# Row comparisons of the small tables: broadcast ids in SBUF against row numbers in PSUM, several chunks an instruction, and a second chunk on ScalarE for every other table

**Profile.** The page is one execution under the profiler, slowest core; times in us unless marked ns, Lnnn a source line. Parts: engine busy times, 40 slices in busy tenths (PEclk is TensorE's granted clock), DMA queues, the critical chain, the costliest instruction groups (busy, mean ns, idle before and its releaser), DMA issues.

```text
span 117.1 us, 3397 instructions
## 1 busy us (share of the span) xinstructions
PE 90.3 (77%) x1470; PEld 73.3 (63%) x1470; DVE 49.6 (42%) x117; ACT 47.3 (40%) x87; POOL 76.2 (65%) x75
## 2 busy tenths in 40 slices
PE   5928999993918999999703089499949997957993
PEld 2306888872807868887502067399639996855890
DVE  4089899999475399300060000423007303004230
ACT  5027868996656479512041031035203412402212
POOL 3777877878877778777767767767767765000000
PEclk9996799999999999999995558999999999999999
DMA  1899999999999981111211222212212222000000
GB/s 47 217 254 276 256 254 257 262 246 250 256 246 266 242 235 35 43 46 50 71 46 46 66 49 55 64 50 55 62 46 66 52 50 62 6 6 6 0 0 1
DMA packets 6631, 13.46 MB, mean 115 GB/s; under 512 B 2132, under 2 KB 2644, under 8 KB 6617
## 3 DMA queue, kind: packets, MB, share of 16 engines
q1 hardware_dynamic: 4440, 8.80, 30.7%
q0 software_dynamic: 2176, 4.46, 14.7%
HBM read 13.25 MB, written 0.00 MB: 113 GB/s over the span
## 4 chain that ended last, share of the span: by engine, by line
POOL 62%; issue 19%; PE 10%; DMA 4%; DVE 1%; POOLq 1%; ACT 1%
POOL rows L248 62%; PE bank_ps L540 3%; PE h_ps L527 2%; DMA rows<-tbl,index 2%; PE gram_ps L492 2%; DMA index<-ids_pt 2%; POOLq L120 1%; PE bank_ps L549 1%; PE bank_ps L505 1%; PE bank_ps L476 1%; DVE z L409 1%; ACT h L302 0%; DVE z L410 0%; DVE pairs L425 0%; ACT y L308 0%
## 5 line engine op out<-in xcount | busy, mean ns | idle before, releaser
L248 POOL DMA_INDIRECT rows<-tbl,index x68 | 75.4, 1109 | 21.7 <-issue 20.4
L393 DVE TENSOR_SCALAR onehot<-ids_bc,row_id 125x512 fp32r<-125x512 int32 x63 | 25.8, 478 | 9.8 <-DMA ids_bc<-ids_small 3.9
L277 ACT ACTIVATE T<-bank_ps 128x512 f32<-128x512 f32 (+1 forms) x20 | 11.2, 568 | 32.4 <-PE bank_ps L476 32.3
L476 PE MATMUL bank_ps<-ident,rows 128*128 128x128 f32 x68 | 11.9, 297 | 15.3 <-DMA rows<-tbl,index 13.6
L459 PE MATMUL bank_ps<-onehot,hi 125*128 125x512 f32 x72 | 19.8, 420 | 2.7 <-DVE onehot L393 2.7
L409 DVE STREAM_TRANSPOSE z<-gram_ps 128x416 f32<-128x416 f32 x4 | 2.5, 616 | 41.2 <-PE gram_ps L492 41.2
L476 PEld LDWEIGHTS bank_ps<-ident,rows 128*128 128x128 f32 x68 | 8.3, 150 | 18.2 <-DMA rows<-tbl,index 15.9
L463 PE MATMUL bank_ps<-onehot,lo 125*128 125x512 f32 x72 | 18.4, 399 | 0.0
L459 PEld LDWEIGHTS bank_ps<-onehot,hi 125*128 125x128 f32 x72 | 13.5, 197 | 6.2 <-ACT hi L264 3.6
L492 PE MATMUL gram_ps<-T 128*27 128x27 f32 x1024 | 13.0, 197 | 5.3 <-issue 4.6
L463 PEld LDWEIGHTS bank_ps<-onehot,lo 125*128 125x128 f32 x72 | 14.1, 196 | 3.1
(11 more groups left out here) (32 smaller groups left out, 45.8 us busy)
## 6 DMA issues: line engine op xcount, KB each, us to landing
raw<-tbl SPq DMA_DIRECT2D x9, 448.0 KB
ids_bc<-ids_small SPq DMA_DIRECT2D x9, 256.0 KB, 8.4
rows<-tbl,index POOLq DMA_INDIRECT x68, 3.5
w1z<-W SPq DMA_DIRECT2D x1, 702.0 KB
w<-W SPq DMA_DIRECT2D x1, 512.0 KB
raw<-tbl SPq DMA_DIRECT2D x9, 52.0 KB
dense_sb<-dense_t SPq DMA_DIRECT2D x1, 256.0 KB, 8.3
w1d<-W SPq DMA_DIRECT2D x1, 256.0 KB
```

Source lines behind the costliest of these rows:

```text
L248: nc.gpsimd.indirect_dma_start(out=rows[:, t, s - 1, :], out_offset=None, in_=tables[n], in_offset=bass.IndirectOffsetOnAxis(ap=index[:, t ...
L277: nc.scalar.activation(slot_columns(t, slots), bank_ps[:, r % RING, 0:len(slots) * P].rearrange("d (s b e) -> d s b e", b=P // 2, e=2), AC ...
L393: nc.vector.tensor_scalar(onehot[0:n, j % 2, c, :], ids_bc[0:n, j, :], row_id[0:n, c:c + 1], None, ALU.is_equal).then_inc(onehot_ready, 1)
L476: last = nc.tensor.transpose(bank_ps[:, r % RING, i * P:(i + 1) * P], rows[:, t, s - 1, :], ident[:])
```

**Timings so far.**

| what | us |
|---|---|
| time, median of 3 (lowest to highest) | 119.38 (119.17 to 119.46) |
| the profiled execution, its own time | 118.9 |
| its span in the profile | 117.1 |
| first comparison on VectorE starts | 6.28 |
| last `lo` subtraction starts (1.21 long) | 46.67 |
| `layer1_dense(0)` starts, behind the last table and group 7 on TensorE | 52.43 |
| last of the 68 gathers ends on GpSimd | 96.44 |
| TensorE, VectorE, ScalarE, GpSimd busy | 90.3, 49.6, 47.3, 76.2 |

**Reference program.**

```python
# ids (512, 26); 26 embedding tables of 1,000 to 125,000 rows, 128 columns; r_dense (512, 128); all float32
e = stack([tbl_n[ids[:, n]] for n in range(26)], axis=1)     # (512, 26, 128)
T = concatenate([r_dense[:, None, :], e], axis=1)            # (512, 27, 128)
Z = einsum('bnd,bmd->bnm', T, T)
z = Z[:, iu0, iu1]                                           # the 351 pairs above the diagonal
h = maximum(concatenate([z, r_dense], axis=1) @ W_top1 + b_top1, 0)   # 512 columns
h = maximum(h @ W_top2 + b_top2, 0)                                   # 256 columns
y = h @ W_top3                                                        # (512, 1)
```

**Patch.**

`row_id` moves from SBUF into eight unused columns of the PSUM tile `h1_ps`. Instead of one `tensor_scalar` a chunk, VectorE runs three `tensor_tensor` comparisons a table, of two, two and three chunks (two, two and two for odd tables). Their operands are the ids, repeated over the chunks by a step of 0, and the row numbers, repeated over the 512 samples by a step of 0. For odd tables ScalarE makes chunk 6 as well as chunk 7, with a second buffer for the distances. The waits of TensorE follow the pieces. The subtraction `lo` stays as it is.

```diff
--- before.py
+++ after.py
@@ -134,12 +134,12 @@
         T = sb("T", [P, B // 2, F, 2])
         ident = sb("ident", [P, P])
         row_id_i = sb("row_id_i", [P, RPP], I32)
-        row_id = sb("row_id", [P, RPP])
-        minus_row_id = sb("minus_row_id", [P, 1])
+        row_id = h1_ps[:, 0, 512 - RPP:]
+        minus_row_id = sb("minus_row_id", [P, RPP])
         one = sb("one", [P, 1])
         scratch = sb("scratch", [P, 1])
         warm = sb("warm", [P, 512], BF16)
-        distance = sb("distance", [P, B])
+        distance = sb("distance", [P, 2, B])
         ids_bc = sb("ids_bc", [P, NS, B], I32)
         raw = sb("raw", [P, RAW, RPP * D])
         hi = sb("hi", [P, 2, RPP * D], F32R)
@@ -250,6 +250,17 @@
                             in_offset=bass.IndirectOffsetOnAxis(ap=index[:, t, n:n + 1], axis=0),
                         ).then_inc(rows_in[t * NG + g], 16)
 
+        def compared(j):
+
+            return RPP - 1 - j % 2
+
+        def pieces(j):
+            return [(0, 2), (2, 4), (4, compared(j))]
+
+        def made_by_scalar(j):
+
+            return sum(RPP - compared(i) for i in range(j + 1))
+
         def slot_columns(t, slots):
             return T[:, t * P // 2:(t + 1) * P // 2, slots[0]:slots[0] + len(slots), :].rearrange("d b s e -> d s b e")
 
@@ -308,22 +319,21 @@
                 nc.scalar.activation(y[:, t * P:(t + 1) * P], bank_ps[0:1, r % RING, 0:P], ACT.Copy
                                      ).then_inc(bank_taken, 1)
 
-            def last_onehot(j):
-
+            def last_onehots(j):
                 n = table_rows(j)
-                c = RPP - 1
                 act.wait_ge(ids_in[j], 16)
-
                 if j >= 1:
-                    act.wait_ge(last_onehot_ready, j)
-                nc.scalar.activation(distance[0:n, :], ids_bc[0:n, j, :], ACT.Abs, bias=minus_row_id[0:n, :]
-                                     ).then_inc(distance_ready, 1)
-                act.wait_ge(distance_ready, j + 1)
+                    act.wait_ge(last_onehot_ready, made_by_scalar(j - 1))
+                for c in range(compared(j), RPP):
+                    nc.scalar.activation(distance[0:n, RPP - 1 - c, :], ids_bc[0:n, j, :], ACT.Abs,
+                                         bias=minus_row_id[0:n, c:c + 1]).then_inc(distance_ready, 1)
+                act.wait_ge(distance_ready, made_by_scalar(j))
 
                 if j >= 2:
                     act.wait_ge(bank_ready, fill_of["table", j - 2] + 1)
-                nc.scalar.activation(onehot[0:n, j % 2, c, :], distance[0:n, :], ACT.Relu, bias=one[0:n, :],
-                                     scale=-1.0).then_inc(last_onehot_ready, 1)
+                for c in range(compared(j), RPP):
+                    nc.scalar.activation(onehot[0:n, j % 2, c, :], distance[0:n, RPP - 1 - c, :], ACT.Relu,
+                                         bias=one[0:n, :], scale=-1.0).then_inc(last_onehot_ready, 1)
 
 
             act.wait_ge(one_ready, 1)
@@ -331,7 +341,7 @@
             act.wait_ge(row_id_ready, 2)
             for j in range(2):
                 high_part(j)
-                last_onehot(j)
+                last_onehots(j)
             act.wait_ge(dense_in, 16)
             nc.scalar.activation(T[:, :, 0, :], dense_sb[:].rearrange("d (b e) -> d b e", e=2), ACT.Copy
                                  ).then_inc(dense_spread, 1)
@@ -342,7 +352,7 @@
                 if 1 <= j <= early:
                     take_group(j - 1)
                 if j + 2 < NS:
-                    last_onehot(j + 2)
+                    last_onehots(j + 2)
             act.wait_ge(weights_in, WEIGHTS)
             for t in range(NT):
                 behind, later, last = groups_around(t)
@@ -379,19 +389,30 @@
 
             nc.vector.memset(gram_ps[:], 0.0).then_inc(gram_cleared, 1)
             dve.wait_ge(row_id_made, 1)
-            nc.vector.tensor_copy(row_id[:], row_id_i[:]).then_inc(row_id_ready, 1)
-            nc.vector.tensor_scalar(minus_row_id[:], row_id_i[:, RPP - 1:RPP], -1.0, None, ALU.mult
+            nc.vector.tensor_copy(row_id, row_id_i[:]).then_inc(row_id_ready, 1)
+            nc.vector.tensor_scalar(minus_row_id[:], row_id_i[:], -1.0, None, ALU.mult
                                     ).then_inc(row_id_ready, 1)
             dve.wait_ge(row_id_ready, 2)
+            def compare(j, low, high):
+
+                n = table_rows(j)
+                ids = ids_bc[0:n, j, :]
+                own = row_id[0:n, low:high]
+                (p_ids, b_step), (p_own, c_step) = ids.ap, own.ap
+                nc.vector.tensor_tensor(
+                    onehot[0:n, j % 2, low:high, :],
+                    bass.AP(ids.tensor, ids.offset, [list(p_ids), [0, high - low], list(b_step)]),
+                    bass.AP(own.tensor, own.offset, [list(p_own), list(c_step), [0, B]]),
+                    ALU.is_equal).then_inc(onehot_ready, 1)
+
             for j in range(NS):
                 n = table_rows(j)
                 dve.wait_ge(ids_in[j], 16)
 
                 if j >= 2:
                     dve.wait_ge(bank_ready, fill_of["table", j - 2] + 1)
-                for c in range(RPP - 1):
-                    nc.vector.tensor_scalar(onehot[0:n, j % 2, c, :], ids_bc[0:n, j, :],
-                                            row_id[0:n, c:c + 1], None, ALU.is_equal).then_inc(onehot_ready, 1)
+                for low, high in pieces(j):
+                    compare(j, low, high)
                 dve.wait_ge(hi_ready, j + 1)
                 nc.vector.tensor_tensor(lo[0:n, j % 2, :], raw[0:n, j % RAW, :], hi[0:n, j % 2, :].bitcast(F32),
                                         ALU.subtract).then_inc(lo_ready, 1)
@@ -451,11 +472,12 @@
                     pe.wait_ge(bank_taken, r - RING + 1)
                 n = table_rows(j)
                 pe.wait_ge(hi_ready, j + 1)
+                ends = [high for _, high in pieces(j)]
                 for c in range(RPP):
-                    if c < RPP - 1:
-                        pe.wait_ge(onehot_ready, (RPP - 1) * j + c + 1)
+                    if c < compared(j):
+                        pe.wait_ge(onehot_ready, len(ends) * j + 1 + sum(c >= e for e in ends))
                     else:
-                        pe.wait_ge(last_onehot_ready, j + 1)
+                        pe.wait_ge(last_onehot_ready, made_by_scalar(j) - (RPP - 1 - c))
                     nc.tensor.matmul(bank_ps[:, r % RING, :], hi[0:n, j % 2, c * D:(c + 1) * D],
                                      onehot[0:n, j % 2, c, :], start=(c == 0), stop=False)
                 pe.wait_ge(lo_ready, j + 1)
```

**Forecast.** The prediction took GpSimd's 68 gathers, not VectorE, to bound the kernel. Of 11.2 us of stretch 4.9 would go and the subtractions' 6.3 stay: 119.4 - 4.9 = 114.5 us, between 112.3 and 117.3 us.

**After the run.** Change in run time: -6.1%.

The changed kernel takes 111.8 us (median; 111.47 to 113.07) against 119.42 us for the kernel before: a ratio of 0.939, 95% interval 0.929 to 0.949. The ratio compares the means of undisturbed executions: it leaves out one of 123.31 us of the kernel before, taken in the slower state that a kernel sometimes falls into. The forecast was 114.5 us, 112.3 to 117.3 us. The profiled execution took 112.1 us, with a span of 110.3 us; before, the profiled one took 118.9 us, with a span of 117.1 us.

A forecast was written before the change was run, and what follows sets the result against it.

The forecast's parts named there:

- 11.2 us of stretch: GpSimd's 68 gathers: mean 1.109 us against 0.94 undisturbed, 68 x 0.165 = 11.2 us, all on the chain that ends last.
- the new comparison leaves GpSimd alone: VectorE's comparisons in the table stage: with one operand in PSUM they should no longer stretch gathers; about 4.9 us go.
- the nine subtractions go on costing 0.7 us each: VectorE's unchanged `lo` subtractions, two SBUF inputs: estimated to keep stretching gathers by 0.7 us each, 6.3 us together.
- a chunk costs 0.61 us: VectorE's comparison in the table stage: about 0.61 us a chunk instead of 0.41, keeping VectorE busy until about 53 us.
- the table stage ends 3 us later on TensorE: TensorE finishes the tables only about 3 us later, though VectorE ends some 5 later.
- the feared 1.2 us: Rival: repeated operands cost 1.2 us a chunk, table stage over 35 us later, about 140 us; slower overall had chance 0.07.
- TensorE's 8.2 us of waits: TensorE's 4.32 and 3.91 us waits for gathered rows after the first pair products; 3 later and 4.9 earlier use them up.
- ScalarE's extra chunks: Four extra chunks on ScalarE, about 1.4 us each, were to stay below VectorE's time for a table.

**Why the kernel became faster than predicted, and which step of the prediction failed.**

The forecast was 114.5 us, the measured median 111.8. The main cause of the measured 7.6 us: VectorE holds up GpSimd's gathers less, and their mean fell from 1109 to 1003 ns. That is 7.2 us over the 68 gathers, and the last gather ends exactly that much earlier. By estimate, about 4 of the 7.2 us are the comparisons', which stretch no gather any more. The other 3 or so are the subtractions', which only meet the gathers at better moments; that part was not foreseen and is luck. With the same merged comparisons and the row numbers back in SBUF the mean gather was 1222 ns and the kernel took 127.25 us. With the old one-chunk `tensor_scalar` and the row numbers in PSUM nothing changed (1118 ns). With the new form and place but one chunk an instruction the mean was 1030 ns, and the comparisons stretched nothing. So form and place are needed together, and the merging is not what frees GpSimd.

The Trainium skill, "SBUF — State Buffer", section "Who interferes with whom", says that a VectorE instruction with at most one SBUF input, outside the two-port modes, does not contend with GpSimd, and that `tensor_scalar` can enter such a mode; the traces agree (0.94 us beside the new comparisons, 1.28 us beside the old). The same section says that a VectorE instruction with two SBUF inputs contends with a GpSimd instruction that reads SBUF, and it infers that a `tensor_tensor` leaves the generation of descriptors alone. The gather reads its indices from SBUF, and most gathers beside such comparisons took 1.97 or 2.50 us. The trace agrees with the first statement; where the inference would let one expect an undisturbed gather, the measurement decides. Whether it is the read of the indices or the descriptors that is held up, no run separates.

- **That the kernel is bound by the gathers, and that 11.2 us of stretch lie on the path: right.** The chain is theirs in both traces, 62% and 59% GpSimd.
- **That the new comparison leaves GpSimd alone: right.** With the subtractions of seven tables left out of the changed kernel, every later gather took 0.94 or 0.95 us.
- **That the nine subtractions go on costing 0.7 us each, 6.3 us together: this step failed.** Of the 11.2 us, 4.9 were forecast to go, and 7.2 went. The stretch left after is 68 x (1.003 - 0.944) = 4.0 us, 3.8 without the first gather, which is 0.43 a subtraction. For the kernel before, 0.7 each was close: the nine gathers that start within a subtraction are 6.7 us longer there, 0.75 each, and by the run of that kernel without seven of the subtractions it is about 0.8 each. What failed is that I carried this price over as the subtraction's own, while it is one of timing: a gather is stretched by what is left of the subtraction when it starts, less about 0.12 us (0.91 left cost 0.79, 0.59 left cost 0.47, 0.20 left cost 0.08). In the changed kernel four subtractions cost 0.8 us, one 0.5, and four only 0.08. The comparisons alone had cost about 3.7 to 4.3 of the 11.2 us, and now cost nothing. That such moments decide is shown by two variants: with one chunk an instruction the mean gather was 1030 ns, and with ScalarE making one chunk of every table 967 ns, where a table's 5.07 us of VectorE hold four gathers almost exactly and eight of the nine subtractions cost 0.06 us each.
- **That a chunk costs 0.61 us and the table stage ends 3 us later on TensorE: too dear.** A chunk took 4.01 / 7 = 0.57 us (the feared 1.2 us did not come), VectorE was done at 49.4 us instead of 53, and TensorE reached the first layer at 51.88 us, 0.55 us earlier than before. Part of what TensorE had waited for in that stage were gathered rows, which now came sooner: 1.87 and 2.86 us of such waits in the kernel before, none after.
- **That TensorE's 8.2 us of waits are used up almost exactly, and nearly all of the gain arrives: right in the outcome, by other terms.** Not 4.9 us on one side and 3 on the other, but 7.2 us of earlier gathers less the 0.55 us by which TensorE too came earlier; of the waits 1.8 us are left. The 7.2 us of the gathers became 6.8 us of the span; the 0.4 us lie in the pause of the last pair products, 2.56 us instead of 2.15, whose cause is open. The medians differ by 7.6 us, the two profiled executions by 6.8 us.
- **ScalarE's extra chunks were passed over as merely affordable.** With VectorE making seven chunks of every table the kernel took 114.36 us, with gathers that ended 2.2 us earlier. TensorE reached the first layer 1.4 us later there, and 24 matmuls of that layer took 4.35 us instead of 2.84, with a granted clock of 0.60. So the full 7.6 us needed ScalarE's share as well; how the loss divides between the later stage and the clock was not isolated.

**What to carry to other kernels.**

Where GpSimd's gathers pace a kernel, look at one gather beside each kind of VectorE instruction before counting VectorE's time: here 7 us were bought with 8 us more of VectorE work. A wait that depends on which instruction starts first has no fixed price; when the rhythm changes, work its price out anew from the start times, and give it a range (0.06 to 0.99 us for the same subtraction in these runs). When one engine's path is shortened by as much as another's idle time, the next limit is reached, and a small relief for it can be worth microseconds.

**What the runs showed of the hardware that I had not expected.**

- A `tensor_tensor` comparison with two SBUF inputs stretched most of the gathers beside it to 1.97 or 2.50 us, more than the `tensor_scalar` (1.28 us), and lost no time itself (1317 ns with the row numbers in SBUF or in PSUM).
- A gather that had started 0.23 us before a subtraction ran in 0.94 us, and the subtraction in 1.22 us: neither was held up, and three more such meetings in the changed kernel went the same way. So a gather seems to need what they share only at its beginning. This is not settled: in the kernel before, two gathers that started 1.47 and 1.48 us ahead of a subtraction, beside comparisons from SBUF, took 1.67 and 1.68 us, where three others so placed took 1.28.
- The rule of what is left when the gather starts, less 0.12 us, also fits the run with the row numbers in SBUF: a gather that started with 1.68 us of the comparison left took 2.50 us, and one with 0.55 us left took 1.36.
- An operand in PSUM does not slow the repeated comparison: 1317 ns in both places.
